# Roots by halves, an earlier warm-up, one transfer for the first weights, and filler products ahead of the first score

## The chip, the cores and the metric

The kernel runs on the 8 cores of one Trainium2 chip, one sequence of 512 tokens on each core. All cores run the same program on different tokens with the same weights, and nothing is exchanged between them. The metric is the device time of the slowest core in microseconds (us), as the median of several runs.

## The reference, cut to what matters

Per sequence a pre-norm transformer layer is computed in float32: attention with 16 query heads of 64 and one shared key/value head, rotary positions and a causal mask, and then a mixture of 8 low-rank experts with the best 2 for each token.

```
h   = layernorm(x)                      # (x - mean) / sqrt(var + eps)
q   = rope(h @ Wq) * scale ;  k, v = split(h @ Wkv) ;  k = rope(k)
x   = x + (softmax(causal(q @ k.T)) @ v) @ Wo
h2  = layernorm(x)
x   = x + experts(h2)                   # the best 2 of 8 experts per token
```

## The kernel before

The 512 tokens lie in four tiles of 128 rows. Tiles 0 and 1 are the first half, tiles 2 and 3 the second. Attention runs in 8 rounds: rounds 0 to 3 take the first half's queries, rounds 4 to 7 the second half's, each with 4 heads, and a round has 4 steps of two heads on one tile (STEPS is 32). The experts follow. Every engine has its own list of instructions, written by hand; the engines meet only at semaphores, and an instruction that waits holds back all that stands behind it on its engine. The rows call the engines PE (TensorE), DVE (VectorE), ACT (ScalarE), POOL (GpSimd) and SP (the queue of SyncE that issues transfers).

The change lies in the stretch ahead of the first scores. There the mean is taken off the tokens before the projections, but the division by the root is not made on the tokens: `xn` holds centred tokens only, and the factor `rstd` is multiplied into the rotary tables `rope` (`scale_table`, L435) and into the values (`copy_values`, L839). So the projections do not wait for the root, while the rotated keys and queries do. The chain is as follows, each step with its line.

1. VectorE takes statistics (`row_stats`, L411; `variances`, L418) and centres (`centre`, L429) the first half, then the second. Then `guard_variances` (L423) adds eps for all four tiles, GpSimd raises the result to the power -1/2 (`roots`, L307), and VectorE refines that with one Newton step of four small dependent operations (`refine_roots`, L453 and L455; `scales`, L445 and L447).
2. VectorE scales the first half's table (L438), makes the rotated keys (`rotate_keys`, L511 and L515) and the cosine and sine parts of round 0's queries (`scale_queries`, L476 and L477). `rotate_first_half` (L503) and GpSimd's `rotate` (L317) add the two parts, each for one half of a head's columns. VectorE then scales the second half's table (L438 again), splits the keys (L523) and, after ScalarE's copies, the queries (L484, L487), each operand into a high and a low part.
3. TensorE first makes WARM_UP = 8 products of the identity with itself that nobody reads (L1240), then turns the first half's tokens (L1003), projects keys and values (L1018) and round 0's queries (L1010), turns the second half's tokens, the first keys (L1028), projects round 1's queries and the second half's keys, turns round 0's queries (L1041), and only then comes the first score (L1059, L1061). VectorE takes each score's maximum (`row_max`, L536).

From round 2 on, VectorE starts a round with `scale_heads` (L568). It needs the reciprocals of the row sums of two rounds before, which go out to memory and come back spread over the partitions by way of SP's queue (L272, L277).

Transfers: SP issues the first two tiles of x, then wkv (keys' and values' weights, 96 KB), wq's first 256 columns (128 KB, round 0's queries), a rotary table, wq's last 512 columns, wo and the experts' weights. ScalarE's queue issues the last two tiles of x, the first rotary table and wq's columns 256 to 511. `wkv_loaded` and `wq_loaded[0]` are semaphores of their own: `project_keys(0)` waits for the one, `project_queries(0)` for the other.

Of the kernel before, what the change touches and what calls it, by code (L numbers as in the profile page):

```python
# [29 lines left out]
P = 128  # L30
# [27 lines left out]
WARM_UP = 8  # L58
# [31 lines left out]
def layer(nc, x_dram, wkv_dram, wq_dram, wo_dram, gate_dram, down_drams, rope_dram, inv_dram, out_dram):  # L90
    with ExitStack() as ctx:
# [6 lines left out]

        ident = sb("ident", [P, P])
# [4 lines left out]
        wq = sb("wq", [P, H * DH])  # L104
        wkv = sb("wkv", [P, 3 * DH])
# [115 lines left out]
        wq_loaded = [sem(f"wq_loaded{k}") for k in range(3)]  # L221
        wkv_loaded, wo_loaded, gate_loaded = (sem(n) for n in ("wkv_loaded", "wo_loaded", "gate_loaded"))
        expert_loaded = {n: sem(n + "_loaded") for n in names}
        w_high, w_split = sem("w_high"), sem("w_split")
        ident_ready, order_ready, power_ready = sem("ident_ready"), sem("order_ready"), sem("power_ready")
        mask_ready = sem("mask_ready")
# [29 lines left out]
        def _(sp):  # L256
            sp.dma_start(x[:, 0:2, :], x_dram[0:2 * P, :].rearrange("(i p) d -> p i d", p=P)).then_inc(x_loaded[0], 16)

            sp.dma_start(wkv[:, :], wkv_dram).then_inc(wkv_loaded, 16)
            sp.dma_start(wq[:, 0:4 * DH], wq_dram[:, 0:4 * DH]).then_inc(wq_loaded[0], 16)  # L260
            sp.dma_start(rope[:, 1, :, :, :], rope_dram[:, 1, :, :, :]).then_inc(rope_loaded[1], 16)
            sp.dma_start(wq[:, 8 * DH:], wq_dram[:, 8 * DH:]).then_inc(wq_loaded[2], 16)
# [24 lines left out]
        def _(pool):  # L287
# [66 lines left out]
            roots(0, slice(0, NT), 1)  # L354
# [4 lines left out]
            for r in range(1, ROUNDS):  # L359
# [5 lines left out]
                if r == COUPLES + 1:  # L365
                    roots(1, tiles(0), 2)
# [19 lines left out]
            roots(1, tiles(1), 3)  # L386
# [4 lines left out]
        def _(dve):  # L391
# [321 lines left out]
            rotate_first_half(0)  # L713
            scale_table(1)
# [3 lines left out]
            for n in range(STEPS):  # L718
# [25 lines left out]
                if r == COUPLES + 1 and s == 3:  # L744
                    refine_roots(1, tiles(0), 2)
# [30 lines left out]
            refine_roots(1, tiles(1), 3)  # L776
# [35 lines left out]
        def _(act):  # L812
# [17 lines left out]
            def copy_values(a):  # L830

                act.wait_ge(kv_in_psum, a + 1)
                act.wait_ge(rstd_ready, 1)
# [99 lines left out]
            act.dma_start(wq[:, 4 * DH:8 * DH], wq_dram[:, 4 * DH:8 * DH]).then_inc(wq_loaded[1], 16)  # L933
# [65 lines left out]
        def _(pe):  # L999
# [6 lines left out]
            def project_queries(r):  # L1006
                a, c = divmod(r, COUPLES)
                for l in range(HT):
                    i = HT * a + l
                    last = nc.tensor.matmul(projected[r][:, l * 2 * P:(l + 1) * 2 * P], xnT[:, i * P:(i + 1) * P],  # L1010
                                            wq[:, c * 2 * P:(c + 1) * 2 * P], start=True, stop=True)
# [400 lines left out]
```

## Time and profile before

| | us |
|---|---|
| median of 3 runs | 139.25 (139.09 to 139.76) |
| the profiled execution | 139.06 |
| its span on the slowest core (core 7) | 137.2 |
| outside the span | 1.86 |
| spans of the 8 cores | 134.5 to 137.2 |
| busy: PE / DVE / ACT / POOL | 124.4 / 97.7 / 88.5 / 37.9 |

The span runs from a core's first to its last instruction. The time is that of the slowest core, so a gain on seven cores is worth nothing if the eighth keeps its time. Times in rows count from the start of each core's own span. A busy PE is no measure of its speed: the clock that it was granted is a column of its own, and in the first microseconds, ahead of the first record of that clock, only the durations of equal products tell which of its two levels (1.2 and 2.4 GHz) it ran at.

### The profile page before, as it was taken

The page shows a single profiled execution, that of the slowest core. Times are in us where ns is not written, and L with a number is a line of the kernel's source. Part 1 is how long each engine was busy: PE and PEld are TensorE (multiplying, and loading weights), DVE is VectorE, ACT ScalarE, POOL GpSimd, SP SyncE. Part 2 cuts the span into 40 slices and gives each one's busy share as a digit, 9 for nine tenths or more (in the row PEclk, how much of TensorE's full clock was granted, in tenths as well). Part 3 has the DMA queues.
Part 4 walks back from the last instruction along what each step waited for, and adds up shares of the span by engine and source line. Part 5 has one row for each costly group of instructions (what it writes and reads, how often), then busy time and mean ns, then how long its engine had stood idle before and what let it go on. Part 6 is the DMA issues. An engine that isn't in the chain of part 4 may idle for free.

```text
span 137.2 us, 2799 instructions; the slowest of 8 cores (134.5 to 137.2 us)
## 1 busy us (share of the span) xinstructions
PE 124.4 (91%) x892; PEld 105.5 (77%) x892; DVE 97.7 (71%) x361; ACT 88.5 (64%) x241; POOL 37.9 (28%) x64
## 2 busy tenths in 40 slices
PE   5856779696998999999999999999999999999992
PEld 5635668575796877897798789779789998999881
DVE  0768879559696987969896668865337897369923
ACT  3214997867878889999778789689614771079010
POOL 5026901504118063062209900000542000640000
PEclk9999689999999999999999999999999999999999
DMA  3699300020201102002001100200110000000001
GB/s 108 189 306 296 105 2 5 23 56 1 76 5 45 32 4 76 5 1 76 2 1 41 43 0 1 79 5 1 40 37 5 0 0 0 0 0 5 19 22 41
DMA packets 9343, 6.02 MB, mean 44 GB/s; under 512 B 1264, under 2 KB 8432, under 8 KB 9328
## 3 DMA queue, kind: packets, MB, share of 16 engines
q1 hardware_dynamic: 8768, 5.45, 13.4%
q10 hardware_dynamic: 560, 0.39, 1.1%
q8 instruction: 7, 0.11, 0.4%
q14 instruction: 8, 0.07, 0.2%
HBM read 5.54 MB, written 0.29 MB: 43 GB/s over the span
## 4 chain that ended last, share of the span: by engine, by line
PE 65%; DVE 12%; DMA 10%; issue 4%; SPq 3%; POOL 3%; ACT 2%; DVEq 0%; ACTq 0%; POOLq 0%
PE psum L1089 12%; PE psum L1073 10%; PE psum L1130 7%; PE psum L1132 7%; PE psum L1131 7%; PE psum L1059 6%; DMA inv_wide<-inverses 5%; PE psum L1061 5%; PE psum L1099 3%; DVE probs L536 3%; PE psum L1041 2%; DMA x<-in_x 2%; DMA inverses<-inv_turned 2%; SPq L272 2%; ACT probs L864 2%
## 5 line engine op out<-in xcount | busy, mean ns | idle before, releaser
L864 ACT ACTIVATE probs<-probs,neg_max 128x128 f32<-128x128 f32 (+3 forms) x64 | 35.3, 555 | 7.3 <-DVE neg_max L536 7.2
L536 DVE CUSTOM_DVE_ANT_0 probs<-psum,mask 128x128 f32<-128x128 f32 (+3 forms) x64 | 28.7, 487 | 9.5 <-PE psum L1061 9.2
L1059 PE MATMUL psum<-k_hi,q_split 128*128 128x256 f32 (+2 forms) x64 | 23.6, 378 | 2.4 <-DVE q_split L487 1.4
L873 ACT ACTIVATE probs_T<-psum 128x256 f32<-128x256 f32 (+3 forms) x32 | 22.2, 694 | 4.3 <-PE psum L1073 4.0
L1073 PE MATMUL psum<-ident,probs 128*128 128x128 f32 x160 | 23.0, 275 | 0.4 <-ACT probs_T L873 0.3
L1089 PE MATMUL psum<-probs_T,v 128*64 128x256 f32 (+1 forms) x192 | 20.6, 352 | 0.0
L1061 PE MATMUL psum<-k_lo,q_split 128*128 128x256 f32 (+2 forms) x64 | 20.5, 331 | 0.0
L1073 PEld LDWEIGHTS psum<-ident,probs 128*128 128x128 f32 x160 | 18.7, 142 | 2.3 <-issue 1.1
L1089 PEld LDWEIGHTS psum<-probs_T,v 128*64 128x64 f32 x192 | 12.4, 136 | 7.1 <-issue 2.0
L1059 PEld LDWEIGHTS psum<-k_hi,q_split 128*128 128x128 f32 x64 | 12.6, 197 | 5.3 <-issue 3.7
L316 POOL TENSOR_TENSOR q_rot<-q_cos,q_sin 128x256 f32<-128x256 f32 x6 | 4.4, 727 | 36.2 <-DVE q_sin L477 36.2
L1061 PEld LDWEIGHTS psum<-k_lo,q_split 128*128 128x128 f32 x64 | 12.7, 198 | 0.4
L864 ACT ACTIVATION_READ_ACCUMULATOR probs<-probs,neg_max 128x1 f32 x64 | 12.2, 191 | 0.0
L381 POOL TENSOR_TENSOR zm_hi<-mask_T,z_hi 128x256 fp32r<-128x256 f32 x4 | 2.9, 732 | 30.9 <-DVE zm_lo L655 30.9
L910 ACT ACTIVATE gated<-psum 128x256 f32<-128x256 f32 x16 | 6.0, 384 | 7.0 <-PE psum L1132 6.7
L568 DVE TENSOR_TENSOR heads_T<-psum,inv_wide 128x512 f32<-128x512 f32 x8 | 5.5, 691 | 6.7 <-DMA inv_wide<-inverses 5.1
L663 DVE TENSOR_TENSOR hidden<-gated,psum 128x256 f32<-128x256 f32 x16 | 6.6, 418 | 3.1 <-ACT gated L910 3.1
L1041 PE MATMUL psum<-ident,q_rot 128*128 128x128 f32 x32 | 5.6, 301 | 3.5 <-POOL q_rot L317 3.3
L1010 PE MATMUL psum<-wq,xnT 128*128 128x256 f32 x32 | 8.3, 382 | 0.3 <-DMA wq<-in_wq 0.3
L1099 PE MATMUL psum<-wo,heads_T 128*128 128x128 f32 x64 | 8.5, 276 | 0.0
L1099 PEld LDWEIGHTS psum<-wo,heads_T 128*128 128x128 f32 x64 | 8.0, 191 | 0.1
L1041 PEld LDWEIGHTS psum<-ident,q_rot 128*128 128x128 f32 x32 | 3.8, 150 | 5.3 <-POOL q_rot L317 4.5
(167 smaller groups left out, 266.7 us busy)
## 6 DMA issues: line engine op xcount, KB each, us to landing
inv_wide<-inverses SPq DMA_DIRECT2D x16, 128.0 KB, 3.1
wo<-in_wo SPq DMA_DIRECT2D x1, 512.0 KB, 9.7
inverses<-inv_turned SPq DMA_DIRECT2D x32, 1.0 KB
wq<-in_wq SPq DMA_DIRECT2D x1, 256.0 KB, 5.8
w_gate<-in_w_gate SPq DMA_DIRECT2D x1, 256.0 KB, 8.1
w_up<-in_w_up SPq DMA_DIRECT2D x1, 256.0 KB, 8.3
b_gate<-in_b_gate SPq DMA_DIRECT2D x1, 256.0 KB, 8.5
b_up<-in_b_up SPq DMA_DIRECT2D x1, 256.0 KB, 8.2
```

The source lines that it names most:

```text
L536: nc.vector.tensor_tensor_reduce(out=probs[s][:, h, 0:(i + 1) * P], in0=scores(n)[:, h, 0:(i + 1) * P], in1=mask[:, S - (i + 1) * P:], sca ...
L864: nc.scalar.activation(at, at, ACT.Exp, bias=neg_max[:, s, h:h + 1], scale=-1.0, accum_out=row_sum[:, s, h:h + 1]).then_inc(exp_done, 1)
L873: nc.scalar.activation(probs_T[r % 2][:, 2 * p:2 * p + 2, 0:i + 1, l * P:(l + 1) * P], turned(m).rearrange("p h (j q) -> p h j q", q=P), A ...
L1041: last = nc.tensor.transpose(out, q_rot[:, 2 * s:2 * s + 2, :].rearrange("p h d -> p (h d)"), ident[:, :])
L1059: nc.tensor.matmul(out, q, k_hi[:, 0:seen_keys(i)], start=h == 0 or not together, stop=False, skip_group_check=True)
L1061: last = nc.tensor.matmul(out, q, k_lo[:, 0:seen_keys(i)], start=False, stop=h == 1 or not together, skip_group_check=True)
L1073: last = nc.tensor.transpose(turned(m)[:, h, j * P:(j + 1) * P], probs[s][:, h, j * P:(j + 1) * P], ident[:, :])
L1089: last = nc.tensor.matmul(mixed[h * DH:(h + 1) * DH, p * HS + lo:(p + 1) * HS], v[:, j, :], probs_T[r % 2][:, 2 * p + h, j, lo:HS], start= ...
L1099: last = nc.tensor.matmul(mixed[:, l * P:(l + 1) * P], heads_T[:, (p * HT + l) * P:(p * HT + l + 1) * P], wo[:, 2 * (r % COUPLES) + p, :], ...
L1130: nc.tensor.matmul(out, w_hi[n][:, at], hi, start=start, stop=False, **more)
L1131: nc.tensor.matmul(out, w_hi[n][:, at], lo, start=False, stop=False, **more)
L1132: return nc.tensor.matmul(out, w_lo[n][:, at], hi, start=False, stop=stop, **more)
```

## The change

It has four parts.

- **Roots by halves.** `guard_variances`, `roots`, `refine_roots` and `scales` are made for each half alone. The first half's Newton step stands behind the centring of the second half, where the common one stood. The second half's stands behind `rotate_first_half(0)`, right ahead of the second half's table. `rstd_ready` now counts to 2.
- **Warm-up.** VectorE fills a tile `warm` with ones as its first instruction; TensorE waits for that, not for GpSimd's identity, and makes 9 products.
- **One transfer.** wkv and wq's first 256 columns lie side by side in one array `first_w` (448 columns, 224 KB), which SP issues in one transfer with one semaphore. `project_keys(0)` waits for it, and `project_queries(0)` waits no more.
- **Filler.** Four more products of `warm` with itself, between `transpose_queries(0)` and the wait for the first score. They write a PSUM bank that the second score overwrites.

```diff
-WARM_UP = 8
+WARM_UP, QUERIES_FILL = 9, 4
...
+        warm = sb("warm", [P, P])
...
-        wq = sb("wq", [P, H * DH])
-        wkv = sb("wkv", [P, 3 * DH])
+        first_w = sb("first_w", [P, 7 * DH])
+        wkv = first_w[:, 0:3 * DH]
+        late_wq = sb("late_wq", [P, (H - 4) * DH])
+        wq = [first_w[:, 3 * DH:] if c == 0 else late_wq[:, (c - 1) * 2 * P:c * 2 * P] for c in range(COUPLES)]
...
-            sp.dma_start(wkv[:, :], wkv_dram).then_inc(wkv_loaded, 16)
-            sp.dma_start(wq[:, 0:4 * DH], wq_dram[:, 0:4 * DH]).then_inc(wq_loaded[0], 16)
+            sp.dma_start(first_w[:, :], first_w_dram).then_inc(first_w_loaded, 16)
             sp.dma_start(rope[:, 1, :, :, :], rope_dram[:, 1, :, :, :]).then_inc(rope_loaded[1], 16)
...
-            roots(0, slice(0, NT), 1)
+            for a in range(HALVES):
+                roots(0, tiles(a), a + 1)
             rotate(0)
...
             def scale_table(a):
                 dve.wait_ge(rope_loaded[a], 16)
-                dve.wait_ge(rstd_ready, 1)
+                dve.wait_ge(rstd_ready, a + 1)
...
+            nc.vector.memset(warm[:, :], 1.0).then_inc(warm_ready, 1)
...
                 variances(0, tiles(a))
+                guard_variances(0, tiles(a))
                 centre(tiles(a))
-            guard_variances(0, slice(0, NT))
-            refine_roots(0, slice(0, NT), 1)
-            scales(0, slice(0, NT)).then_inc(rstd_ready, 1)
+            refine_roots(0, tiles(0), 1)
+            scales(0, tiles(0)).then_inc(rstd_ready, 1)
             scale_table(0)
             rotate_keys()
             scale_queries(0)
             rotate_first_half(0)
+            refine_roots(0, tiles(1), 2)
+            scales(0, tiles(1)).then_inc(rstd_ready, 1)
             scale_table(1)
...
+            def fill(count):
+                for _ in range(count):
+                    nc.tensor.matmul(psum[:, 0, 0:P], warm[:, :], warm[:, :], start=True, stop=True)
+
+            pe.wait_ge(warm_ready, 1)
+            fill(WARM_UP)
             pe.wait_ge(ident_ready, 2)
-            for _ in range(WARM_UP):
-                nc.tensor.matmul(psum[:, 0, 0:P], ident[:, :], ident[:, :], start=True, stop=True)
             turn_tokens(0)
-            pe.wait_ge(wkv_loaded, 16)
+            pe.wait_ge(first_w_loaded, 16)
             project_keys(0)
-            pe.wait_ge(wq_loaded[0], 16)
             project_queries(0)
...
             transpose_queries(0)
+            fill(QUERIES_FILL)
             pe.wait_ge(k_ready, 1)
             pe.wait_ge(q_ready, 1)
```

VectorE from the first half's statistics to the first half's table, before:

```order
L411 BN_STATS stats<-x 128x6 x2
L418 BN_AGGR mean_var<-stats 128x2 x2
L429 TENSOR_SCALAR xn<-x,mean_var 128x128 x2
L411 BN_STATS stats<-x 128x6 x2
L418 BN_AGGR mean_var<-stats 128x2 x2
L429 TENSOR_SCALAR xn<-x,mean_var 128x128 x2
L423 TENSOR_SCALAR norm_tmp<-mean_var 128x4
L453 TENSOR_TENSOR norm_tmp<-norm_tmp 128x4
L455 TENSOR_TENSOR norm_tmp<-norm_tmp 128x4
L445 TENSOR_SCALAR norm_tmp<-norm_tmp 128x4
L447 TENSOR_TENSOR rstd<-norm_tmp 128x4
L438 TENSOR_SCALAR rope<-rope,rstd 128x2x64 x2
```

The same place now (the changed kernel has its own line numbers: L429 is now `guard_variances`, L435 `centre`, L444 `scale_table`):

```order
L417 BN_STATS stats<-x 128x6 x2
L424 BN_AGGR mean_var<-stats 128x2 x2
L429 TENSOR_SCALAR norm_tmp<-mean_var 128x2
L435 TENSOR_SCALAR xn<-x,mean_var 128x128 x2
L417 BN_STATS stats<-x 128x6 x2
L424 BN_AGGR mean_var<-stats 128x2 x2
L429 TENSOR_SCALAR norm_tmp<-mean_var 128x2
L435 TENSOR_SCALAR xn<-x,mean_var 128x128 x2
L459 TENSOR_TENSOR norm_tmp<-norm_tmp 128x2
L461 TENSOR_TENSOR norm_tmp<-norm_tmp 128x2
L451 TENSOR_SCALAR norm_tmp<-norm_tmp 128x2
L453 TENSOR_TENSOR rstd<-norm_tmp 128x2
```

The guard that GpSimd's power waits for has moved ahead of the centring of its half, and the second half's statistics now stand between it and the Newton step.

VectorE from the queries' sine part to the split of the first queries, before:

```order
L477 TENSOR_TENSOR q_sin<-psum,rope 128x512
L503 TENSOR_TENSOR q_rot<-q_cos,q_sin 128x8x32
L438 TENSOR_SCALAR rope<-rope,rstd 128x2x64 x2
L523 SCALAR_TENSOR_TENSOR k_lo<-psum,k_hi 128x256
L484 TENSOR_TENSOR q_split<-psum,q_split 64x256
```

And now:

```order
L483 TENSOR_TENSOR q_sin<-psum,rope 128x512
L509 TENSOR_TENSOR q_rot<-q_cos,q_sin 128x8x32
L459 TENSOR_TENSOR norm_tmp<-norm_tmp 128x2
L461 TENSOR_TENSOR norm_tmp<-norm_tmp 128x2
L451 TENSOR_SCALAR norm_tmp<-norm_tmp 128x2
L453 TENSOR_TENSOR rstd<-norm_tmp 128x2
L444 TENSOR_SCALAR rope<-rope,rstd 128x2x64 x2
L529 SCALAR_TENSOR_TENSOR k_lo<-psum,k_hi 128x256
L490 TENSOR_TENSOR q_split<-psum,q_split 64x256
```

The second half's four small operations stand ahead of the second table, the split of the keys and the split of the queries.

TensorE from its start to the first score, now (before, the first row was 8 products of `ident`, the row of 4 products of `warm` was not there, and `first_w` was wkv in the keys' rows and wq in the queries' row):

```order
L1247 MATMUL psum<-warm 128x128 x9
L1012 MATMUL psum<-ident,xn 128x128 x2
L1027 MATMUL psum<-first_w,xnT 128x192 x2
L1019 MATMUL psum<-first_w,xnT 128x256 x2
L1012 MATMUL psum<-ident,xn 128x128 x2
L1037 MATMUL psum<-ident,k_rows 128x128 x2
L1019 MATMUL psum<-late_wq,xnT 128x256 x2
L1027 MATMUL psum<-first_w,xnT 128x192 x2
L1050 MATMUL psum<-ident,q_rot 128x128 x4
L1247 MATMUL psum<-warm 128x128 x4
L1068 MATMUL psum<-k_hi,q_split 128x256
```

No other product has changed its place.

## Rows read from the trace of the kernel before

**Rows 1.** Spans and mean granted TensorE clock of cores

```profile
core 3: 137.2 us, clock 0.988
core 7: 137.2 us, clock 0.988
```

**Rows 2.** Page, part 4: shares of the chain that ended last

```profile
PE 65%; DVE 12%; DMA 10%; issue 4%; SPq 3%; POOL 3%; ACT 2%; DVEq 0%; ACTq 0%; POOLq 0%
```

**Rows 3.** Timeline, VectorE, core 7: start, us, instruction, [idle before <- releaser]

```profile
0.86 0.13 DVE L702 MEMSET row_inv<- 128x32 f32 x2 [0.86 <-PEq L1394]
...
4.75 0.48 DVE L429 TENSOR_SCALAR xn<-x,mean_var 128x128 f32<-128x128 f32 x2
...
6.35 0.16 DVE L423 TENSOR_SCALAR norm_tmp<-mean_var 128x4 f32<-128x4 f32 x1
7.74 0.16 DVE L453 TENSOR_TENSOR norm_tmp<-norm_tmp 128x4 f32<-128x4 f32 x1 [1.23 <-POOL norm_tmp L307]
...
8.61 0.48 DVE L438 TENSOR_SCALAR rope<-rope,rstd 128x128 f32<-128x128 f32 x2
...
9.93 0.68 DVE L476 TENSOR_TENSOR q_cos<-psum,rope 128x512 f32<-128x512 f32 x1
...
13.40 0.42 DVE L484 TENSOR_TENSOR q_split<-psum,q_split 64x256 fp32r<-64x256 f32 x1 [0.54 <-ACT q_split L854]
...
15.18 0.29 DVE L536 CUSTOM_DVE_ANT_0 probs<-psum,mask 128x128 f32<-128x128 f32 x1
...
18.09 0.42 DVE L536 CUSTOM_DVE_ANT_0 probs<-psum,mask 128x256 f32<-128x256 f32 x1 [1.32 <-PE psum L1061]
```

**Rows 4.** Timeline, GpSimd, core 7: the power

```profile
6.67 1.04 POOL L307 TENSOR_TENSOR norm_tmp<-norm_tmp,minus_half 128x4 f32<-128x4 f32 x1 [4.11 <-DVE norm_tmp L423]
```

**Rows 5.** Timeline, TensorE, core 7, up to the first score

```profile
1.41 3.67 PE L1240 MATMUL psum<-ident 128*128 128x128 f32 x16 [1.41 <-POOL ident L292]
...
6.19 0.89 PE L1018 MATMUL psum<-wkv,xnT 128*128 128x192 f32 x4 [0.56 <-ACT xnT L820]
7.40 1.13 PE L1010 MATMUL psum<-wq,xnT 128*128 128x256 f32 x4 [0.33 <-DMA wq<-in_wq]
...
12.30 0.66 PE L1041 MATMUL psum<-ident,q_rot 128*128 128x128 f32 x4 [0.28 <-POOL q_rot L317]
14.41 0.35 PE L1059 MATMUL psum<-k_hi,q_split 128*128 128x256 f32 x1 [1.45 <-DVE q_split L487]
```

**Rows 6.** Timeline, TensorE, core 6: the first keys and queries

```profile
5.96 0.89 PE L1018 MATMUL psum<-wkv,xnT 128*128 128x192 f32 x4 [0.56 <-ACT xnT L820]
6.68 1.03 PE L1010 MATMUL psum<-wq,xnT 128*128 128x256 f32 x4
```

**Rows 7.** Timeline, TensorE, core 0: the same products

```profile
6.32 1.62 PE L1018 MATMUL psum<-wkv,xnT 128*128 128x192 f32 x4 [0.56 <-ACT xnT L820]
7.73 1.91 PE L1010 MATMUL psum<-wq,xnT 128*128 128x256 f32 x4
```

**Rows 8.** Timeline, core 3: the first queries, TensorE and VectorE

```profile
8.04 1.22 PE L1010 MATMUL psum<-wq,xnT 128*128 128x256 f32 x2 [0.96 <-DMA wq<-in_wq]
...
10.22 0.69 DVE L476 TENSOR_TENSOR q_cos<-psum,rope 128x512 f32<-128x512 f32 x1 [0.42 <-PE psum L1010]
```

**Rows 9.** Transfers, core 7: keys' weights, size, us from issue to landing

```profile
wkv<-in_wkv SPq DMA_DIRECT2D x1, 96.0 KB, 3.8
```

**Rows 10.** Issue of keys' weights on SP's queue, core 7: start, us

```profile
1.29 0.45 SPq L259 DMA_DIRECT2D wkv<-in_wkv  x1
```

**Rows 11.** Stretches, core 7: busy time by engine, granted clock (PEclk), DMA

```profile
15.00:18.50 3.50, 3.31 (x17) 3.02 (x17) 1.99 (x14) 3.42 (x14) 2.35 (x3) 0.51 0.07 23
```

**Rows 12.** Stretches, core 3, the same columns

```profile
7.00:9.50 2.50, 1.54 (x5) 1.20 (x5) 1.69 (x8) 0.00 (x0) 0.49 (x1) 0.63 1.11 329
```

**Rows 13.** Timeline, VectorE, core 0: the first maxima of the third step

```profile
17.24 0.42 DVE L536 CUSTOM_DVE_ANT_0 probs<-psum,mask 128x256 f32<-128x256 f32 x1 [0.50 <-PE psum L1061]
```

**Rows 14.** Timeline, VectorE, core 7: the first wait for spread reciprocals

```profile
30.11 0.69 DVE L568 TENSOR_TENSOR heads_T<-psum,inv_wide 128x512 f32<-128x512 f32 x1 [1.40 <-DMA inv_wide<-inverses]
```

More of the change, by code:

```diff
@@ L87, in wait_reuse, with layer @@
         engine.wait_ge(semaphore, count)
-def layer(nc, x_dram, wkv_dram, wq_dram, wo_dram, gate_dram, down_drams, rope_dram, inv_dram, out_dram):
+def layer(nc, x_dram, first_w_dram, wq_dram, wo_dram, gate_dram, down_drams, rope_dram, inv_dram, out_dram):
     with ExitStack() as ctx:
@@ L220, in layer @@
         rope_scaled, rstd_ready = sem("rope_scaled"), sem("rstd_ready")
-        wq_loaded = [sem(f"wq_loaded{k}") for k in range(3)]
-        wkv_loaded, wo_loaded, gate_loaded = (sem(n) for n in ("wkv_loaded", "wo_loaded", "gate_loaded"))
+        wq_loaded = [sem(f"wq_loaded{k}") for k in range(2)]
+        first_w_loaded, wo_loaded, gate_loaded = (sem(n) for n in ("first_w_loaded", "wo_loaded", "gate_loaded"))
         expert_loaded = {n: sem(n + "_loaded") for n in names}
@@ L225, in layer @@
         ident_ready, order_ready, power_ready = sem("ident_ready"), sem("order_ready"), sem("power_ready")
+        warm_ready = sem("warm_ready")
         mask_ready = sem("mask_ready")
@@ L365, in _ @@
                 if r == COUPLES + 1:
-                    roots(1, tiles(0), 2)
+                    roots(1, tiles(0), 3)
             def second_mask(a):
@@ L385, in _ @@
             second_mask(0)
-            roots(1, tiles(1), 3)
+            roots(1, tiles(1), 4)
             mask_inputs(1)
@@ L744, in _ @@
                 if r == COUPLES + 1 and s == 3:
-                    refine_roots(1, tiles(0), 2)
+                    refine_roots(1, tiles(0), 3)
                     normalise(tiles(0))
@@ L775, in _ @@
             hide(0, 2)
-            refine_roots(1, tiles(1), 3)
+            refine_roots(1, tiles(1), 4)
             hide(0, 3)
@@ L832, in copy_values @@
                 act.wait_ge(kv_in_psum, a + 1)
-                act.wait_ge(rstd_ready, 1)
+                act.wait_ge(rstd_ready, a + 1)
                 if a == 0:
@@ L1010, in project_queries @@
                     last = nc.tensor.matmul(projected[r][:, l * 2 * P:(l + 1) * 2 * P], xnT[:, i * P:(i + 1) * P],
-                                            wq[:, c * 2 * P:(c + 1) * 2 * P], start=True, stop=True)
+                                            wq[c], start=True, stop=True)
                 last.then_inc(q_in_psum, 1)
@@ L1018, in project_keys @@
                     last = nc.tensor.matmul(kv_ps[a][:, l, :, :].rearrange("p m d -> p (m d)"),
-                                            xnT[:, i * P:(i + 1) * P], wkv[:, :], start=True, stop=True)
+                                            xnT[:, i * P:(i + 1) * P], wkv, start=True, stop=True)
                 last.then_inc(kv_in_psum, 1)
@@ L1247, in _ @@
             turn_keys(0)
-            pe.wait_ge(wq_loaded[1], 16)
+            pe.wait_ge(wq_loaded[0], 16)
             project_queries(1)
@@ L1268, in _ @@
                 if r == 1 and s == 0:
-                    pe.wait_ge(wq_loaded[2], 16)
+                    pe.wait_ge(wq_loaded[1], 16)
                 if s == 0 and 1 <= r < ROUNDS - 1:
@@ L1382 @@
     attention = {
-        "wkv": np.concatenate([wk, wk_rot, wkv[:, DH:]], axis=1), "wq": wq, "wo": wo, "gate_w": gate_w.T,
+        "first_w": np.concatenate([wk, wk_rot, wkv[:, DH:], wq[:, :4 * DH]], axis=1), "late_wq": wq[:, 4 * DH:],
+        "wo": wo, "gate_w": gate_w.T,
     }
```

4 lines of the change are left out of this document (2 added, 2 removed).

## The prediction

> **What bounds the kernel now.** I looked at the cores first [rows 1]: the slowest are 3 and 7 with 137.2 us each, and the profiled execution took 139.06 us, so 1.86 us lie outside the span. Then the chain that ended last [rows 2]: TensorE holds 65% of it. Ahead of the first scores the chain runs through VectorE and GpSimd, and later TensorE is the bound. All of the later work starts from the first scores and no step of it starts at a fixed time, so what the first stretch gains or loses comes out at the end, unless a wait in between takes it back.
>
> The timelines give the stretch step by step, on core 7 [rows 3]. VectorE has made the guard at 6.35 and then stands idle 1.23 us for GpSimd's power, which takes 1.04 us [rows 4]. The Newton step begins at 7.74, the first table at 8.61, the cosine part at 9.93, the split of the first queries at 13.40, after 0.54 us of idle for ScalarE's copy, and the first maximum at 15.18. TensorE is idle 1.45 us ahead of the first score at 14.41 [rows 5]. Soon after that its granted clock falls to 0.51 of full speed, the 1.2 GHz level, for nearly all of 15.0 to 18.5 [rows 11].
>
> **Roots by halves, first half.** The guard moves to where the first centring starts now, 4.75 [rows 3]. It lasts 0.16, and from its end to the power 0.16 passed before (6.51 to 6.67) [rows 3, 4]. The power then runs from about 5.1 to 6.1, while VectorE works on the second half. VectorE's work up to the Newton step ends where the guard ended, plus one more small operation in line (some 0.1): about 6.6. The power is done by then, so the Newton step begins at 6.6 in place of 7.74, a gain of 1.1 us for the table, the rotated keys (which need the first weights) and all behind them. GpSimd does two powers one after the other, 1.04 us each at most, both done by about 7.2 while it would otherwise wait; nothing is queued behind them until the queries' rotation.
>
> **Second half's Newton step.** It costs VectorE 8.61 - 7.74 = 0.87 us [rows 3], now between the first half's rotation and the second table. Behind it the keys' and queries' splits are queued. The idle 0.54 ahead of the split at 13.40 hides that much; 0.33 us remain on the path, since ScalarE's copy comes earlier by the same 1.1 us and VectorE becomes the later of the two. Without that cover it would cost 0.87.
>
> **Warm-up.** VectorE's first memset starts at 0.86, two tiles of 32 columns in 0.13 [rows 3]; by elements, 128 columns are 0.26 at most. TensorE then starts at about 1.1 in place of 1.41 [rows 5]. The 8 products took 3.67 us, 0.46 each, so nine end at about 5.2, which is when the first turned tokens come (their centring is 0.1 later by the guard). No delay for the tokens on a core that warms up as core 7 did. What it may buy is the clock: in core 0 the first keys take 1.62 us and the queries 1.91 [rows 7], in core 6 0.89 and 1.03 [rows 6], so core 0 ran these at 1.2 GHz after the same warm-up. On the path that is worth nothing in core 0 before, since its queries are ready by 9.64 and the table was later. It is worth something only in the changed kernel, below.
>
> **Filler.** Four products are 0.92 us at 2.4 GHz (half of the warm-up's 0.46 each) and 1.84 at 1.2 GHz. They lie behind the turned queries in the idle 1.45 [rows 5]. With full clock they end ahead of the first score; at 1.2 GHz they would end about 0.3 late. If the clock then holds, core 7 gains what the low level cost: it waited 1.32 us for the third step's scores, and in core 0 that wait was 0.50 [rows 3, 13]. That is 0.82. Later waits of VectorE may shrink or grow with it, so I take 0.65, with bounds 0 (the clock falls all the same) and 0.82.
>
> **One transfer.** This is the unknown. It is issued where wkv was, at 1.29 [rows 10]. Keys now wait for all 224 KB. Lower bound: wkv's own landing, 1.29 + 3.8 = 5.1 [rows 9, 10]. Upper bound: the landing of wq's first columns, which TensorE met at 7.40 in core 7 and 8.04 in core 3 [rows 5, 8], while core 6 had them by 6.68 without a wait [rows 6]. So cores differ by over a microsecond. The bytes ahead in the queue are the same; one issue (some 0.5 us) and one gap between transfers fall away. I take 0.5 us ahead of wq's old landing: 6.9 in core 7, 7.5 in core 3, about 6 in core 6. From the start of the keys to the end of the queries pass 1.75 us at 2.4 GHz (6.68 + 1.03 - 5.96) [rows 6], and 3.3 at 1.2 GHz (7.73 + 1.91 - 6.32) [rows 7]. VectorE would be ready for the cosine part at 9.93 - 1.1 = 8.8. So weights that land by 7.0 cost nothing at full clock, and each microsecond later costs one; at 1.2 GHz they have to land by 5.4.
>
> The Trainium skill speaks on both sides here. "DMA: Bandwidth & Descriptors" says in its "Rules for kernel authors" to coalesce many small transfers into a large one; in its section on why a DMA increments its semaphore by 16 it says that the engines which carry a transfer finish independently, and only the full count means that all has landed. By the first, the landing would come near wkv's 5.1 and the transfer would cost nothing; by the second, a straggler among the queries' columns now holds up the keys too, and the upper bound applies. The trace of before does not decide between them.
>
> **The sum.** Core 7: 1.1 - 0.33 + 0.65 - 0 = 1.4, so 135.8. Core 3: with weights at 7.5 the cosine part starts at 7.5 + 1.75 + 0.1 = 9.35 in place of 10.22 [rows 8], 0.87 earlier, less 0.33: 0.5, so 136.7. The slowest of eight is one or the other; I take 136.2, a gain of 1.0. Against the profiled execution that is 138.06, and with the 0.19 by which the median of the runs (139.25) lies above it, 138.2 us.
>
> **Rivals.**
>
> 1. The root's gain waits for the weights. Where they land as late as wq's columns did (8.04 in core 3), the cosine part starts at 9.9, 0.3 earlier, and the second Newton step takes that back. Core 3 keeps 137.2, and the time stays at 139.2. For it: the wait for wq in core 3 was 0.96 us and in core 7 0.33 [rows 5, 8]. The wait for spread reciprocals (1.40 us in core 7 [rows 14]) can give the same end: it may swallow or return a microsecond on whichever core is slowest, by when the cores' transfers meet. That the warm-up or the filler doesn't hold the clock belongs here too: then the 0.65 is missing in core 7, which alone leaves 136.4.
>
> 2. Slower: keys that wait leave TensorE idle from about 5.7 until the weights land, and that costs the clock. In core 3 TensorE waited from about 7.1 to 8.04 and the granted clock in 7.0 to 9.5 is 0.63, so it fell to 1.2 GHz there [rows 8, 12]. With the keys held back as well, the idle stretch is longer and more work comes after it. At 1.2 GHz the cosine part starts 3.4 us behind the landing: 10.9 for 7.5 and 11.4 for 8.0, in place of 10.22, and with 0.33 for the Newton step core 3 loses 1.0 to 1.5. Time: 140.2 to 140.7, I say 140.4. It decides from a landing at 10.22 - 0.33 - 3.4 = 6.5 us on a core whose clock is low then. Against it: the earlier warm-up, and core 7, which waited for wq's columns 0.33 us and kept its clock until 15.0.
>
> 3. Larger gain: the transfer lands by 7.0 on every core and the clock holds. Then core 3 too has 1.1 - 0.33 and what it lost waiting (0.42), 1.2 in all, and core 7 1.4; the slowest is at 135.9 or below, and 137.4 to 137.9 comes out, I say 137.5.
>
> **How the numbers follow.** Forecast 138.2 (from 137.8 to 138.7): 0.38. Rival 3, 137.5: 0.14. Rival 1, 139.2 (138.7 to 139.7): 0.20. Rival 2, 140.4: 0.28. A measurement of this kernel tells about 0.5% from no change, 0.7 us, so faster means below 138.55. The forecast lies there in four fifths of its cases, with rival 3: 0.14 + 0.32, with a little of rival 1, 0.48. Within 0.5%: the rest of the forecast and most of rival 1, 0.23. Slower: rival 2 with a tail of rival 1, 0.29. The range reaches from rival 3's centre to rival 2's, 137.3 to 140.5: it leaves out the lower part of rival 3 and the upper half of rival 2, together 2 in 10. As cases of both signs hold most of the chance, the forecast's own range is 137.8 to 138.7.
>
> **What would show it.** VectorE's Newton step starting at 6.6 and the idle for the power gone: the first step. The four small operations behind the first half's rotation, and no idle ahead of the queries' split: the second. The keys' row with a wait for `first_w`, and when it ends on each core: the transfer, the step that I am least sure of. The keys' and queries' durations on all eight cores (0.9 and 1.0, or 1.6 and 1.9), the granted clock around 7 to 11 and 15 to 18.5 us: warm-up and filler. The prediction is wrong if the first weights land later than 7.5 on the slowest core, or if TensorE runs the first projections there at 1.2 GHz.

## The result, and the profile after

The changed kernel takes 141.69 us (141.28 to 142.31), the kernel before, run on the same chip beside it, 139.50 us (139.09 to 140.68). The ratio is 1.0162, with a 95% interval of 1.0112 to 1.0212: slower by 2.2 us between the medians. The forecast was 138.2 and a gain. The profiled execution took 141.83 us, its slowest core now is core 1. A program on all 8 cores has a fast and a slow state, and all ratios here are of executions in the fast one, while the medians are of all executions.

First the spans of the cores [rows 1], then the chain [rows 2]:

```profile
core 1: 140.0 us, clock 0.987
...
core 7: 139.1 us, clock 0.975
```

```profile
PE 70%; DVE 14%; issue 4%; DMA 4%; ACT 3%; POOL 2%; SPq 1%; DVEq 0%; ACTq 0%
```

TensorE and VectorE hold more of the chain, transfers less. All eight cores lose in the same stretch: their first scores come 0.9 to 2.5 us later than before. These are rows of the timeline of core 7 with its engines side by side (start, duration, engine, instruction, idle before and its releaser; `...` stands for rows left out); they answer to [rows 3 to 5]:

```profile
4.99 0.80 POOL L312 TENSOR_TENSOR norm_tmp<-norm_tmp,minus_half 128x2 f32<-128x2 f32 x1 [2.44 <-DVE norm_tmp L429]
...
6.24 0.79 POOL L312 TENSOR_TENSOR norm_tmp<-norm_tmp,minus_half 128x2 f32<-128x2 f32 x1 [0.45 <-DVE norm_tmp L429]
...
6.39 0.15 DVE L459 TENSOR_TENSOR norm_tmp<-norm_tmp 128x2 f32<-128x2 f32 x1
6.39 0.92 PE L1027 MATMUL psum<-first_w,xnT 128*128 128x192 f32 x4 [0.79 <-DMA first_w<-in_first_w]
...
6.78 0.17 DVE L451 TENSOR_SCALAR norm_tmp<-norm_tmp 128x2 f32<-128x2 f32 x1
...
7.15 1.03 PE L1019 MATMUL psum<-first_w,xnT 128*128 128x256 f32 x4
7.25 0.48 DVE L444 TENSOR_SCALAR rope<-rope,rstd 128x128 f32<-128x128 f32 x2
...
8.57 0.68 DVE L482 TENSOR_TENSOR q_cos<-psum,rope 128x512 f32<-128x512 f32 x1
...
9.89 0.43 DVE L509 TENSOR_TENSOR q_rot<-q_cos,q_sin 128x256 f32<-128x256 f32 x1
9.93 0.96 POOL L322 TENSOR_TENSOR q_rot<-q_cos,q_sin 128x256 f32<-128x256 f32 x1 [2.91 <-DVE q_sin L483]
...
10.23 0.69 DVE L459 TENSOR_TENSOR norm_tmp<-norm_tmp 128x2 f32<-128x2 f32 x1
...
10.95 0.16 DVE L461 TENSOR_TENSOR norm_tmp<-norm_tmp 128x2 f32<-128x2 f32 x1
...
11.07 1.27 POOL L335 TENSOR_TENSOR q_cos<-heads_T,rope 128x512 f32<-128x512 f32 x1 [0.17 <-POOL q_rot L322]
11.15 1.21 DVE L451 TENSOR_SCALAR norm_tmp<-norm_tmp 128x2 f32<-128x2 f32 x1
...
11.44 1.06 PE L1247 MATMUL psum<-warm 128*128 128x128 f32 x8
...
12.29 1.26 POOL L336 TENSOR_TENSOR q_sin<-heads_T,rope 128x512 f32<-128x512 f32 x1
12.39 1.18 DVE L453 TENSOR_TENSOR rstd<-norm_tmp 128x2 f32<-128x2 f32 x1
...
13.63 0.72 POOL L322 TENSOR_TENSOR q_rot<-q_cos,q_sin 128x256 f32<-128x256 f32 x1
13.68 0.96 DVE L444 TENSOR_SCALAR rope<-rope,rstd 128x128 f32<-128x128 f32 x2
...
15.00 0.42 DVE L490 TENSOR_TENSOR q_split<-psum,q_split 64x256 fp32r<-64x256 f32 x1
...
16.00 0.55 PE L1068 MATMUL psum<-k_hi,q_split 128*128 128x256 f32 x1 [3.50 <-DVE q_split L493]
```

Until 9.93 all goes as forecast or better: the first Newton step at 6.39, the cosine part at 8.57, 1.36 us earlier than in [rows 3]. Then come the second half's four small operations (L459, L461, L451, L453) on 128 x 2 elements. The first half's step began with such an operation at 6.39 and took 0.15 for it; here three of the four take 0.69, 1.21 and 1.18. Each ends within 0.03 us of the end of a GpSimd operation (10.92 against 10.89, 12.36 against 12.34, 13.57 against 13.55). The one that falls into the gap between two of them (10.95) takes 0.16. No row shows a wait: the time stands in the operation's own duration and counts as busy, and VectorE's busy time on the page of the slowest core rose from 97.7 to 101.3 us.

Not every GpSimd operation does this. The first half's own step (6.39 to 7.14) ran beside GpSimd's power for the second half (6.24 to 7.03), and its four operations took 0.15 to 0.17 each. The operations that VectorE's ends fall on are the rotation and the two multiplications of GpSimd, on 128 x 256 and 128 x 512 elements.

The second table starts at 13.68 (11.59 before), the first score at 16.00 in place of 14.41 [rows 5], behind 3.50 us of an idle TensorE. The stretches of core 7 show the clock from there on (busy by engine, granted clock, DMA), to be set beside [rows 11]:

```profile
14.50:18.00 3.50, 2.00 (x8) 1.78 (x8) 2.93 (x11) 0.44 (x3) 1.45 (x2) 0.51 0.20 71
18.00:21.50 3.50, 3.41 (x18) 3.37 (x18) 1.99 (x12) 3.40 (x13) 0.00 (x0) 0.52 0.01 2
```

That is some seven microseconds at the 1.2 GHz level in core 7, before 3.5. On cores 0, 1 and 6 the low stretch was shorter (clocks of 0.66 to 0.81 over 18.0 to 21.5).

Core 1, the slowest, lost one thing more. Alone of the eight it ran its first keys and queries at the 1.2 GHz level (1.62 and 1.91 us). So its cosine part waited for TensorE and came at 9.74, where the other cores had theirs at 8.17 to 8.63, and its first score came last:

```profile
9.74 0.69 DVE L482 TENSOR_TENSOR q_cos<-psum,rope 128x512 f32<-128x512 f32 x1 [0.82 <-PE psum L1019]
...
17.18 0.55 PE L1068 MATMUL psum<-k_hi,q_split 128*128 128x256 f32 x1 [3.49 <-DVE q_split L493]
```

### The profile page after: what moved, and what is told of

The parts are those of the page before. It is cut to its first block, busy times and chain, and to the rows that moved or that the text cites. A ratio compares the mean times of both kernels' runs of the same rounds, so it can differ in the third digit from the quotient of the medians.

```text
span 140.0 us, 2827 instructions; the slowest of 8 cores (137.8 to 140.0 us)
## 1 busy us (share of the span) xinstructions
PE 126.9 (91%) x902; PEld 108.4 (77%) x902; DVE 101.3 (72%) x367; ACT 88.7 (63%) x241; POOL 38.3 (27%) x65
## 4 chain that ended last, share of the span: by engine, by line
PE 70%; DVE 14%; issue 4%; DMA 4%; ACT 3%; POOL 2%; SPq 1%; DVEq 0%; ACTq 0%
PE psum L1098 12%; PE psum L1082 10%; PE psum L1139 7%; PE psum L1140 7%; PE psum L1141 7%; PE psum L1068 6%; PE psum L1070 5%; PE psum L1108 3%; DVE probs L542 3%; PE psum L1247 3%; DMA inv_wide<-inverses 3%; PE psum L1019 2%; PE psum L1050 2%; DVE q_sin L483 2%; ACT probs L873 2%
## 5 line engine op out<-in xcount | busy, mean ns | idle before, releaser
L936 ACT ACTIVATE yT<-psum 128x256 f32<-128x256 f32 (+1 forms) x3 | 1.3, 454 | 9.8 <-PE psum L1141 9.8
```

## Experiments

Three theories of the loss stood at the start. P: VectorE's small operations are held (kept from finishing) by GpSimd's large ones, each for as long as the GpSimd operation of the moment lasts. L: four chained small operations are slow by themselves. T: the time is lost in the merged transfer, the warm-up or the filler. Ratios are to the kernel before on the same chip; the runs are spread over four chips, so ratios and not times are to be compared. In the edits and rows below `...` stands for lines left out.

| run | us | ratio | 95% |
|---|---|---|---|
| e1_newton_early | 137.78 | 0.9925 | 0.9881 to 0.9970 |
| e2_roots_alone | 141.68 | 1.0196 | 1.0135 to 1.0257 |
| e3_common_root | 138.18 | 0.9944 | 0.9914 to 0.9975 |
| e4_quiet_pool | 139.31 | 1.0028 | 0.9982 to 1.0073 |
| e5_newton_pool | 137.96 | 0.9914 | 0.9881 to 0.9947 |
| e6_newton_psum | 140.40 | 1.0087 | 1.0051 to 1.0122 |
| e7_long_filler | 140.38 | 1.0087 | 1.0055 to 1.0120 |
| e8_no_filler | 138.17 | 0.9924 | 0.9898 to 0.9950 |
| e9_two_transfers | 138.16 | 0.9899 | 0.9835 to 0.9963 |
| e10_table_psum | 137.41 | 0.9856 | 0.9797 to 0.9916 |
| e11_old_warm_up | 138.12 | 0.9879 | 0.9805 to 0.9953 |
| e12_roots_psum | 138.76 | 0.9943 | 0.9901 to 0.9985 |

**Another place for the same four operations (e1).**

```diff
             scales(0, tiles(0)).then_inc(rstd_ready, 1)
+            refine_roots(0, tiles(1), 2)
+            scales(0, tiles(1)).then_inc(rstd_ready, 1)
             scale_table(0)
...
             rotate_first_half(0)
-            refine_roots(0, tiles(1), 2)
-            scales(0, tiles(1)).then_inc(rstd_ready, 1)
```

> The changed kernel with the second half's Newton step moved: its four small operations stand right behind the first half's, ahead of the first table, where GpSimd has nothing to do. Theory P (the four operations, whose two inputs or output lie in SBUF, are each held until GpSimd's large operation of the moment has ended): here they take about 0.9 us in all, as the first half's do, so the first table starts near 8.1 us, the second table directly behind the first half's rotation (near 10.8), the first score near 13.9 in place of 16.0, and the time is 138.4 to 139.2 (ratio to the kernel before 0.992 to 0.998). Theory L (small dependent operations are slow by themselves when they stand on four chained waits, wherever they stand): some 3.4 us again, the table near 10.5, time over 141.5. Theory T (what costs the time is the merged transfer, the warm-up or the filler): the place of the step changes little, time 141 to 142.

Core 7, VectorE's second Newton step, the second table and TensorE's first score:

```profile
6.89 0.16 DVE L459 TENSOR_TENSOR norm_tmp<-norm_tmp 128x2 f32<-128x2 f32 x1
7.08 0.16 DVE L461 TENSOR_TENSOR norm_tmp<-norm_tmp 128x2 f32<-128x2 f32 x1
7.28 0.17 DVE L451 TENSOR_SCALAR norm_tmp<-norm_tmp 128x2 f32<-128x2 f32 x1
7.48 0.16 DVE L453 TENSOR_TENSOR rstd<-norm_tmp 128x2 f32<-128x2 f32 x1
...
10.54 0.94 DVE L444 TENSOR_SCALAR rope<-rope,rstd 128x128 f32<-128x128 f32 x2
...
13.37 0.36 PE L1068 MATMUL psum<-k_hi,q_split 128*128 128x256 f32 x1 [0.56 <-DVE q_split L493]
```

The same four operations take 0.75 us together (6.89 to 7.64) where GpSimd is idle. L and T fall: transfer, warm-up and filler are all still in, and the kernel is faster than before. The ratio lies at the fast end of what was expected (0.992 to 0.998): the first score came at 13.37, not 13.9, and the mean granted clock of the span was 0.998 to 1.000 on all eight cores, where the changed kernel had 0.972 to 0.988. The second table, which still stands beside GpSimd's half of the rotation, takes 0.94 here too.

**One part alone, and that part undone (e2, e3).** e2 is the kernel before with the roots by halves only; e3 is the changed kernel with the common root put back.

> The kernel before with one part of the change alone: a root for each half, with the second half's Newton step behind the first half's rotation. Transfers, warm-up and no filler as before. Theory P: the second half's Newton step takes some 3.4 us beside GpSimd's work as in the changed kernel, the first score comes at 15.7 to 16.1, and the time is 141 to 142 (ratio 1.011 to 1.021), so this part carries the whole loss. Theory T: ratio 0.993 to 1.000, the loss is in the other parts.

> The changed kernel with one part undone: one root and one Newton step for all four tiles, as before. Merged transfer, warm-up on the tile of ones and filler stay. Theory P: no small operation stands beside GpSimd's large ones, first score near 14.4 as before; what the other three parts give is at most the 0.65 us that the prediction gave to the filler: time 138.7 to 139.7 (ratio 0.994 to 1.001). Theory T: still slow, ratio over 1.01.

e2 carries the whole loss, e3 none. e3 also measures the rest of the sum: merged transfer, warm-up and filler together give 0.0056 (0.0025 to 0.0086), about 0.8 us. VectorE and GpSimd of core 0 in e2, whose line numbers are 5 lower:

```profile
9.88 0.96 POOL L317 TENSOR_TENSOR q_rot<-q_cos,q_sin 128x256 f32<-128x256 f32 x1 [3.23 <-DVE q_sin L478]
10.18 0.68 DVE L454 TENSOR_TENSOR norm_tmp<-norm_tmp 128x2 f32<-128x2 f32 x1
10.89 0.16 DVE L456 TENSOR_TENSOR norm_tmp<-norm_tmp 128x2 f32<-128x2 f32 x1
11.01 1.26 POOL L330 TENSOR_TENSOR q_cos<-heads_T,rope 128x512 f32<-128x512 f32 x1 [0.17 <-POOL q_rot L317]
11.09 1.21 DVE L446 TENSOR_SCALAR norm_tmp<-norm_tmp 128x2 f32<-128x2 f32 x1
```

**The same place, GpSimd kept still (e4).**

```diff
             def scale_late_queries():
-                pool.wait_ge(rope_scaled, HT)
+                pool.wait_ge(rope_scaled, NT)
```

> The changed kernel with one wait changed on GpSimd: its two products for the late queries wait for both tables and not for the first alone, so GpSimd stands idle while VectorE does the second half's Newton step, which stays where it is. Theory P: the first of the four operations is still held by GpSimd's half of the rotation (until near 10.9 us in core 7), the other three then take about 0.16 each, the second table starts near 11.6 in place of 13.7 and the first score comes near 14.2 in place of 16.0. GpSimd's late queries come about 1.3 us later, near 12.5, so part of the gain may be given back there: time 139 to 140.3 (ratio 0.997 to 1.006). Theory L: the four operations keep 3.4 us and the time stays at 141.7 or more.

Core 7, VectorE:

```profile
10.28 0.68 DVE L459 TENSOR_TENSOR norm_tmp<-norm_tmp 128x2 f32<-128x2 f32 x1
10.99 0.16 DVE L461 TENSOR_TENSOR norm_tmp<-norm_tmp 128x2 f32<-128x2 f32 x1
11.19 0.17 DVE L451 TENSOR_SCALAR norm_tmp<-norm_tmp 128x2 f32<-128x2 f32 x1
11.39 0.16 DVE L453 TENSOR_TENSOR rstd<-norm_tmp 128x2 f32<-128x2 f32 x1
11.66 0.48 DVE L444 TENSOR_SCALAR rope<-rope,rstd 128x128 f32<-128x128 f32 x2
...
17.83 0.42 DVE L542 CUSTOM_DVE_ANT_0 probs<-psum,mask 128x256 f32<-128x256 f32 x1 [2.13 <-PE psum L1070]
```

As P says: only the operation beside GpSimd's half of the rotation is held, the table takes 0.48, not 0.96, and the first score comes at 13.51. But the late queries' rotation then ends at 15.77, TensorE waits for it, and VectorE stands idle 2.13 us for the third step's scores. The gain is given back: the same time as before.

**The same place, GpSimd at work, other operands (e6, e10).** If the hold comes from how the operands are read, it must vanish with GpSimd left as it is. In e6 the variance and the scratch column lie in PSUM, so that no operation has two inputs in SBUF, and the one with a single input has it in PSUM:

```diff
+                var, b, root = psum[:, 2, 0:HT], psum[:, 2, HT:2 * HT], norm_tmp[0][:, 2, tiles(1)]
...
+                norm_done(nc.vector.tensor_tensor(b, root, var, ALU.mult))
...
+                norm_done(nc.vector.tensor_tensor(b, root, b, ALU.mult))
...
+                norm_done(nc.vector.tensor_scalar(b, b, -0.5, 1.5, ALU.mult, ALU.add))
...
+                nc.vector.tensor_tensor(rstd[0][:, tiles(1)], root, b, ALU.mult).then_inc(rstd_ready, 1)
```

> The changed kernel with the second half's Newton step in its place, behind the first half's rotation and beside GpSimd's work, but with its variance and its scratch column in PSUM (one more small VectorE operation ahead of the second centring writes the variance there). Each of the four operations then reads one tile in SBUF and one in PSUM, or PSUM alone. Theory P in its narrow form (an operation is held when it would read SBUF through the path that GpSimd uses, that is with two inputs in SBUF or, for one input, when input and output are both in SBUF): all four take 0.15 to 0.25 us while GpSimd works on, the second table starts near 11.0 to 11.4 in place of 13.7, the first score comes at 13.9 to 14.4, time 137.8 to 139.0. Rival B (VectorE is held by GpSimd's work whatever it reads, or at its write into SBUF): the operations, or the last of the four alone, take up to 1.2 us each, the second table starts at 12.4 or later, time 140 to 142.

Core 7, VectorE and GpSimd:

```profile
9.79 0.96 POOL L322 TENSOR_TENSOR q_rot<-q_cos,q_sin 128x256 f32<-128x256 f32 x1 [3.29 <-DVE q_sin L496]
10.09 0.15 DVE L468 TENSOR_TENSOR psum<-norm_tmp,psum 128x2 f32<-128x2 f32 x1
10.28 0.17 DVE L470 TENSOR_TENSOR psum<-norm_tmp,psum 128x2 f32<-128x2 f32 x1
10.48 0.17 DVE L472 TENSOR_SCALAR psum<-psum 128x2 f32<-128x2 f32 x1
10.68 0.16 DVE L474 TENSOR_TENSOR rstd<-norm_tmp,psum 128x2 f32<-128x2 f32 x1
10.92 1.27 POOL L335 TENSOR_TENSOR q_cos<-heads_T,rope 128x512 f32<-128x512 f32 x1 [0.17 <-POOL q_rot L322]
10.95 2.55 DVE L444 TENSOR_SCALAR rope<-rope,rstd 128x128 f32<-128x128 f32 x2
12.14 1.26 POOL L336 TENSOR_TENSOR q_sin<-heads_T,rope 128x512 f32<-128x512 f32 x1
```

The step is free of the hold: 0.15 to 0.17 each beside the rotation that held the first of them for 0.69 in the changed kernel. The expected time was missed all the same, and 140.40 lies in rival B's range; the rows tell them apart. The hold moved one row on: the two multiplications of the table, SBUF to SBUF, now meet GpSimd's two large operations and last 2.55 us in place of 0.48. In e6 only the last of the four writes SBUF, and it starts 0.07 us before the rotation ends, so a hold at the write is not ruled out there. e10 adds a table that multiplies with scales in PSUM and writes SBUF:

```diff
+                nc.vector.tensor_tensor(rope[:, 1, :, :, :], rope[:, 1, :, :, :],
+                                        psum[:, 2, 2 * HT:3 * HT].unsqueeze(1).unsqueeze(3)
+                                        .broadcast_to([P, 2, HT, DH]), ALU.mult).then_inc(rope_scaled, HT)
```

> The kernel with the second half's Newton step in PSUM, in its place beside GpSimd's work, and now the second table too without a path shared with GpSimd: its two multiplications by a column in SBUF (held for 2.55 us in core 7 there) become one multiplication of the table in SBUF with the scales in PSUM. Nothing else is changed. Theory P in the narrow form: the table takes 0.4 to 0.55 us from about 11.1, though GpSimd works on its late queries; the splits of the queries then wait for ScalarE's copies again, the first score comes near 13.2 in place of 15.2 to 16, time 137.3 to 138.3 (ratio 0.987 to 0.995). Rival B (any operation of that size that writes SBUF there is held): the table again takes 1.2 to 2.5 us, time 139.5 to 140.8.

Core 7, GpSimd, VectorE and TensorE's first score:

```profile
10.51 1.27 POOL L335 TENSOR_TENSOR q_cos<-heads_T,rope 128x512 f32<-128x512 f32 x1 [0.17 <-POOL q_rot L322]
10.64 0.42 DVE L481 TENSOR_TENSOR rope<-rope,psum 128x256 f32<-128x256 f32 x1
...
12.50 0.36 PE L1091 MATMUL psum<-k_hi,q_split 128*128 128x256 f32 x1 [0.56 <-DVE q_split L515]
```

The table takes 0.42 us in the midst of GpSimd's operation, though it writes SBUF, and the first score comes at 12.50, 1.9 us earlier than before. This version has the lowest ratio of all, 0.9856, and beats both kernels, though its interval overlaps that of e1.

The Trainium skill, "SBUF — State Buffer", section "Who interferes with whom", has this rule: VectorE and GpSimd share one pair of SBUF ports; a VectorE instruction takes it when it has two inputs in SBUF, against a GpSimd instruction that reads SBUF, or when it runs in a 2-port mode; whichever starts first keeps it for its whole instruction. These rows agree: two inputs in SBUF (L453, 1.18), at most one (e6's four operations, 0.15 to 0.17; e10's table, 0.42), and who starts first (GpSimd's rotation at 13.63, the second table at 13.68, which took 0.96). L451 (1.21) and the table of e6 (2.55) have one input in SBUF and write to SBUF; that they run in a 2-port mode no row shows. One place does not agree: beside GpSimd's power, which started at 6.24 and reads SBUF, the first half's operations with two inputs in SBUF took 0.15 to 0.16. By the measurement, then, a GpSimd operation need not hold VectorE for as long as its row lasts; why the power does not, no run shows.

**Is it the clock (e7)?** The changed kernel with 18 filler products.

> The changed kernel with 18 filler products in place of 4 ahead of the first score. TensorE is then busy from 11.4 until near 15.6 us and idle for under half a microsecond ahead of the first score at 16.0 (core 7). Theory C (of the loss, the low clock behind the idle 3.5 us is one part of its own): the granted clock stays at the 2.4 GHz level through the first scores, the time falls by 0.5 to 1.3 us against the changed kernel, to 140.4 to 141.2, and what remains above the kernel before is the 1.6 us by which the first score is later. Rival: the clock is of no weight, since VectorE sets the pace there, and the time stays at 141.7 within 0.3.

It took 140.38 us. In core 7 the first score still stands at 15.68 behind 0.38 us of idle, and the clock stays high:

```profile
15.00:18.50 3.50, 2.63 (x22) 2.26 (x20) 2.78 (x14) 1.71 (x9) 0.84 (x2) 1.00 0.07 22
```

By the central values the low clock holds about 0.0075 of the loss of 0.0162, some 1.0 us, and the rest, 0.0087 or 1.2 us, stays with the later first score. The two intervals overlap a little (1.0112 to 1.0120), so the split is not settled.

**What the other parts are worth (e5, e8, e9, e11, e12).** e8 is e1 without the filler, e9 is e1 with two transfers as before, e11 is e1 with the old warm-up, e5 has the second Newton step on GpSimd behind its powers, and e12 is e2 with the operands of e10.

e8, as expected before it ran:

> The kernel with the second half's Newton step behind the first half's (which took 0.9925 of the time before), without the four filler products. TensorE is then idle some 1.6 us ahead of the first score. If the filler is what holds the clock there: the granted clock falls to the 1.2 GHz level for one stretch of some microseconds around 15 to 20 us on most cores, third step's wait of VectorE up by some 0.8, time 138.3 to 139.0. If the clock holds without it, because the first score comes earlier: 137.5 to 138.0.

e9, as expected before it ran:

> The kernel with the second half's Newton step behind the first half's (0.9925 of the time before), with the merged transfer undone: keys' and values' weights and the first queries' columns come in two transfers as before, the keys wait for the first alone and the queries for the second. If merging is worth something: TensorE waits again for the queries' columns on some cores (until 7 to 8 us), the cosine part on these starts 0.3 to 1.0 us later, time 138.1 to 138.9. If it is worth nothing, since VectorE is ready for the cosine part only near 8.9: 137.5 to 138.1.

e11, as expected before it ran:

> The same kernel as the last but one comparison starts from (second half's Newton step behind the first half's, merged transfer, filler), with the warm-up undone: eight products on GpSimd's identity in place of nine on VectorE's tile of ones. If the earlier start of the warm-up is worth something, more cores run their first projections at the 1.2 GHz level (1.6 and 1.9 us in place of 0.9 and 1.0) and the cosine part comes up to 1.2 us later there: time 138.1 to 138.9. If not: 137.5 to 138.1.

e5, as expected before it ran:

> The changed kernel with the second half's Newton step on GpSimd, right behind its two powers, where it has nothing else to do until the first queries' rotation near 10 us. VectorE issues none of the four operations: its first table comes behind the first half's step (7.25 in core 7) and its second table directly behind the first half's rotation. The cosine part then starts near 8.6 as in the changed kernel, the second table near 10.2, the first score near 13.1 to 13.4, time 137.0 to 137.8, 0.3 to 0.7 below the version with the step ahead of the first table. Rival: GpSimd's small operations, some 0.3 us each, now meet VectorE's table and keys' operations between 7.1 and 8.6 and hold each of them; the cosine part comes 0.3 to 0.6 later and nothing is gained: 137.6 to 138.2.

e12, as expected before it ran:

> The kernel before with a root for each half alone (transfers, warm-up and no filler as before), and with the second half's Newton step and second table through PSUM as in the version that took 0.9856 of the time before. Against the roots alone (1.0196) it differs by the operands of these operations only. Theory P: the loss is gone and the half's earlier root shows, time 137.4 to 139.2 (ratio 0.986 to 0.998); what it stays above 137.4 is what merged transfer, warm-up and filler are worth together, at most 1.5 us. Rival: with late weights and no filler the earlier root is worth nothing and the kernel stays at 139.4 or above.

The times of e8, e9 and e11 (138.12 to 138.17) lie at or between the borders of their two expected ranges, and their ratios can't be told from e1's: the intervals overlap widely.

The clock of e8 does tell something. Over its executions the mean granted clock of the span was 0.987 or lower in 11 of 40 core spans, against 1 of 80 in e1 and 1 of 80 in e3, which have the filler; all others had 0.996 or more. In the profiled execution of e8 cores 3 and 5 had 0.55 and 0.61 in 15.0 to 18.5, behind 1.45 us of an idle TensorE, while core 7 had 1.00 behind the same 1.45. So the filler does hold the clock where the idle time is short; what that is worth in time is less than these runs resolve.

Without the merged transfer (e9) the queries waited up to 1.00 us again. The warm-up shows no worth in time. In the profiled executions the first keys ran at the 1.2 GHz level (1.62 to 1.65 us) on 24 of 80 cores with the earlier warm-up and on 16 of 32 with the old one; but from one execution to the next that varied from 1 to 4 of 8 cores and from 3 to 6 of 8.

e5 missed its forecast of 137.0 to 137.8: 137.96 lies in the rival's range, but not by the rival's mechanism. GpSimd's small operations took 0.19 to 0.22 each, and the table beside them kept its 0.48. On cores 3, 4 and 5 the first score came at 12.74 to 12.99, earlier than on any core of e1 (13.18). But on cores 0, 2, 6 and 7 the projections ran at the low clock; in core 7 the cosine part waited 0.82 us for them, until 9.74, and the 0.7 us saved on VectorE found no use there.

e12 is as fast as theory P expected. It lies 0.0087 above e10, which is 1.2 us for the three other parts together; the intervals overlap (to 0.9916 and from 0.9901), so the size is not settled, and e3 puts the same parts at about 0.8.

## Why the prediction was wrong, point by point

- **What bounds the kernel:** right. The first score of core 7 came 1.59 us later, and its span grew by 1.9.
- **First half's root:** right, and a little small. The step came at 6.39 in place of the forecast 6.6, about where the common guard had stood (6.35 [rows 3]) and not behind it, and the gain was 1.36 in place of 1.1 us; the powers of two columns took 0.80 where 1.04 had been taken as a bound.
- **Second half's Newton step: the step that failed.** "It costs VectorE 8.61 - 7.74 = 0.87 us [rows 3]", 0.54 of it hidden. It cost four times that. The second table started 2.09 us later though the first half came 1.36 earlier, so the step took 3.45. The cover was there, nearly as forecast: the split at 15.00 waited for nothing, and from the table's start to it passed 1.32 in place of 1.81, which is -0.49. So 2.96 us came onto the path where 0.33 had been forecast. For the first score of core 7 that makes -1.36 + 3.45 - 0.49 = +1.60; measured is 1.59 (14.41 to 16.00). What the sum left out is the hold beside GpSimd's rotation and multiplications (e1, e4, e10): the operations had been priced by rows from a place where GpSimd waits for VectorE, and put where it works. The warning was in the trace of before, in rows that the prediction did not look at. On core 7 the second table, of the same shape as the first (0.48 [rows 3]), took 0.94 beside GpSimd's half of the rotation:

```profile
11.29 0.96 POOL L317 TENSOR_TENSOR q_rot<-q_cos,q_sin 128x256 f32<-128x256 f32 x1 [3.58 <-DVE q_sin L477]
11.59 0.94 DVE L438 TENSOR_SCALAR rope<-rope,rstd 128x128 f32<-128x128 f32 x2
```

- **Warm-up:** it began at 1.10, as forecast. Its worth can't be seen in time (e11), and it did not keep core 1, the slowest, at the high level.
- **Filler:** forecast 0.65, "bounds 0 (the clock falls all the same)". The clock fell, because the idle time to be filled had grown from 1.45 to some 4.4 us (4.38 in core 0 of e2, which has no filler): four products last 1.06, and 3.50 were left. The low clock then cost some 1.0 us by the central values of e7. Where the step does not stand in the way the filler did what it was meant to do: the clock held in e1 and e3 and fell in a quarter of the core spans of e8. Its gain in time can't be told from nothing (e1 against e8).
- **One transfer:** the term that was least sure came out better than forecast. The weights were there at 6.39 in core 7 and by 6.07 in core 3 (forecast 6.9 and 7.5), the cosine part of core 3 came at 8.43 (forecast 9.35), and the keys and queries took 0.9 and 1.0 us on seven cores. e9 shows no gain in time that could be measured. From issue to landing the transfer took 3.1 to 5.1 us over the eight cores; before, the keys' weights took 3.2 to 4.8 and the queries' first columns 3.9 to 6.2. Of the two sides that the Trainium skill has in "DMA: Bandwidth & Descriptors", coalescing ("Rules for kernel authors") agrees in that the landing came ahead of the two transfers' end (7.40 and 8.04 [rows 5, 8]). The section on the semaphore by 16 agrees in that the keys of core 7 had to wait 0.79 us for all of it, until 6.39 and not near 5.1. No run here shows whether a straggler or the size alone set that moment.
- **Rivals:** the loss has the sign of rival 2 and is larger (141.69 against 140.4, and above the range's 140.5). Rival 2's price showed on core 1 alone, and with it a sign that the prediction had named, first projections at 1.2 GHz on the slowest core: its cosine part came 3.43 us behind the start of its keys, where rival 2 had 3.4. That a wait for weights caused it is not shown, as the keys of core 1 waited 0.57 us for ScalarE's copy and four cores with the same wait ran at full clock. On the other seven cores the loss has nothing of rival 2's mechanism. No case let VectorE and GpSimd hold each other.

## What to carry to other kernels

A small operation costs what its row says only beside the same neighbours: look at which large operations GpSimd runs where it is to go, and at operations of one shape that take different times in one trace, for a hold between VectorE and GpSimd stands in the duration and not as idle time. A hold can be avoided by the place (e1), or by one operand in PSUM (e10); keeping GpSimd still only moves the wait to those who need its work (e4). When one held operation is freed, check which one stands next in its place (e6).

## What the runs showed of the hardware

A VectorE operation of 128 x 2 elements, 0.16 us by itself, lasted up to 1.21 us beside a GpSimd operation of 1.27, and two of 128 x 128, 0.48 by themselves, 2.55. With one of two inputs in PSUM the same work ran at its own pace. Not each GpSimd operation holds: beside the power, 0.79 us long, VectorE's small operations kept their 0.15 to 0.17. GpSimd loses as well: its half of the rotation takes 0.96 us where VectorE's half starts just ahead of it (9.89 and 9.93), and 0.72 where it starts ahead of VectorE's next operation, which is then the one that waits (13.63 and 13.68).

TensorE's clock fell around an idle stretch of 3.50 us on all eight cores of the changed kernel. Behind one of 1.45 us both happened: in the kernel before it fell in core 7 [rows 5, 11] and held in core 0, in e8 it fell in cores 3 and 5 and held in core 7. With four products in that idle time, which leave 0.56 us of it, it held in 79 of 80 core spans of e1.
